# Projection products of full-precision operands, made as three products of split operands

### What does this kernel compute?

```python
xn = layernorm(x)                                  # x: (32, 256, 128) f32
q, k, v = (xn @ W + b for W, b in ((Wq, bq), (Wk, bk), (Wv, bv)))   # D = 128, 16 heads of 8
q_norm = sum(abs(q), per head)
_, index = top_k(q_norm, 27)                       # 27 queries of each head attend, causally
...
attn = scatter(softmax(q[index] @ k.T * scale) @ v, index) @ Wo + bo
x_hyper = project_to_ball(xn @ Wp + bp)
dist = arccosh(1 + 2 * |x_hyper - c|^2 / ((1 - |x_hyper|^2) (1 - |c|^2)))   # 8 centroids
top_v, top_i = top_k(-dist, 2)                     # the two experts of a token
out = x + attn + sum(softmax(top_v) * expert[top_i](xn))   # experts: 128 -> 512 -> 128, gelu
```

### What was edited?

The turned rows are rounded to fp32r by ScalarE's copy (`xn_hi`), and VectorE subtracts that from `ps_xt` for the remainder (`xn_lo`). The weights are split once, at the start of the stage. Each product becomes three: high by high, high by low, low by high. TensorE waits for VectorE's subtraction (`xt_parted`) where it waited for ScalarE's copy.

```diff
@@ buffers
-        xn_t = s.sb("xn_t", [P, 2, T])
+        xn_hi = s.sb("xn_hi", [P, 2, T], F32R)
+        xn_lo = s.sb("xn_lo", [P, 2, T], F32R)
+        w_hi = s.sb("w_hi", [D, NP + D], F32R)
+        w_lo = s.sb("w_lo", [D, NP + D], F32R)
@@ VectorE
+            def part_w(cols, w):
+                v.tensor_copy(w_hi[:, cols], w).then_inc(w_hi_copied, 1)
+
+            def low(b):
+                i = b.mod(2)
+                v.wait_ge(xt_copied, b.upto())
+                if b.after(2):
+                    v.wait_ge(projected, b.upto(lag=2))
+                v.tensor_tensor(xn_lo[:, i, :], ps_xt[:, i, :], xn_hi[:, i, :].bitcast(F32), ALU.subtract).then_inc(xt_parted, 1)
...
+            part_w(slice(0, NP), k.w_proj[:, :])
+            part_w(slice(NP, NP + D), k.wk[:, :])
             for j in range(3):
                 moments(first.plus(j), nothing, nothing)
+            v.wait_ge(w_hi_copied, 2)
+            v.tensor_tensor(w_lo[:, 0:NP], k.w_proj[:, :], w_hi[:, 0:NP].bitcast(F32), ALU.subtract)
+            v.tensor_tensor(w_lo[:, NP:NP + D], k.wk[:, :], w_hi[:, NP:NP + D].bitcast(F32), ALU.subtract).then_inc(w_parted, 1)
+            low(first)
@@ VectorE, in each step, behind moments(b+3) and the rankings, ahead of the choices and sums(b-2)
+                if b.plus(1).exists:
+                    low(b.plus(1))
@@ TensorE, turn(b)
-                    pe.wait_ge(xt_copied, b.upto(lag=1))
+                    pe.wait_ge(xt_parted, b.upto(lag=1))
@@ TensorE, ahead of the first step, and in each step
+            pe.wait_ge(w_parted, 1)
...
-                pe.wait_ge(xt_copied, b.upto())
                 if b.after(2):
                     pe.wait_ge(kept, b.upto(lag=2))
+                pe.wait_ge(xt_parted, b.upto())
                 for c in range(TC):
-                    pe.matmul(ps_pr[i][:, c, 0:NP], k.ones_bf[0:3, :], k.bias3[:, 0:NP], start=True, stop=False)
-                    pe.matmul(ps_pr[i][:, c, 0:NP], xn_t[:, i, c * P:(c + 1) * P], k.w_proj[:, :], start=False, stop=True)
-                pe.matmul(ps_k[i][:, :], k.wk[:, :], xn_t[:, i, :], start=True, stop=True).then_inc(projected, 1)
+                    col, pr = slice(c * P, (c + 1) * P), ps_pr[i][:, c, 0:NP]
+                    pe.matmul(pr, k.ones_bf[0:3, :], k.bias3[:, 0:NP], start=True, stop=False)
+                    pe.matmul(pr, xn_hi[:, i, col], w_hi[:, 0:NP], start=False, stop=False)
+                    pe.matmul(pr, xn_hi[:, i, col], w_lo[:, 0:NP], start=False, stop=False)
+                    pe.matmul(pr, xn_lo[:, i, col], w_hi[:, 0:NP], start=False, stop=True)
+                pe.matmul(ps_k[i][:, :], w_hi[:, NP:NP + D], xn_hi[:, i, :], start=True, stop=False)
+                pe.matmul(ps_k[i][:, :], w_hi[:, NP:NP + D], xn_lo[:, i, :], start=False, stop=False)
+                pe.matmul(ps_k[i][:, :], w_lo[:, NP:NP + D], xn_hi[:, i, :], start=False, stop=True).then_inc(projected, 1)
@@ ScalarE
-                act.activation(xn_t[:, i, :], ps_xt[:, i, :], ACT.Copy).then_inc(xt_copied, 1)
+                act.activation(xn_hi[:, i, :], ps_xt[:, i, :], ACT.Copy).then_inc(xt_copied, 1)
```

More of the change, by code:

```diff
@@ L354, in project @@
             "x_tposed", "xt_copied", "projected", "kept"))
-        (shift_made, squared, summed, qn_tposed, qn_copied, topped, idx_stored, idx_loaded, idx_tposed, measured, chosen, hot_ready, ranked,
+        (shift_made, squared, summed, qn_tposed, qn_copied, topped, idx_stored, idx_loaded, idx_tposed, measured, chosen, w_hi_copied, w_parted, xt_parted, hot_ready, ranked,
          place_links, rad_links, rad_made, root_made) = (s.sem(n) for n in (
             "shift_made", "squared", "summed", "qn_tposed", "qn_copied", "topped", "idx_stored", "idx_loaded", "idx_tposed", "measured", "chosen",
-            "hot_ready", "ranked", "place_links", "rad_links", "rad_made", "root_made"))
+            "w_hi_copied", "w_parted", "xt_parted", "hot_ready", "ranked", "place_links", "rad_links", "rad_made", "root_made"))
         block = stack.enter_context(nc.Block())
```

### What does the profiler show before the change?

How to read it: one execution, slowest core, us unless ns; L and a number is a source line. 1 busy time by engine, 2 the same in 40 slices (tenths; PEclk the granted TensorE clock), 3 DMA queues, 4 the chain that set the end, 5 groups by cost and what they waited for, 6 DMA issues and landing times. The chain is left out here.

```text
span 708.9 us, 16027 instructions
## 1 busy us (share of the span) xinstructions
PE 550.0 (78%) x4766; PEld 429.8 (61%) x4766; DVE 461.1 (65%) x1431; ACT 459.6 (65%) x1226; POOL 415.6 (59%) x518
## 2 busy tenths in 40 slices
PE   1699998108478788888774099999999998989980
PEld 0344443005355556565552099999999998989970
DVE  3345777774365666655561068888888797878881
ACT  0599997004377777767772087887877887778760
POOL 4367778940466666666666216666556265665664
PEclk9999999555799999989995579999999999999995
DMA  1377777415766665556541457347545446554440
GB/s 50 99 230 227 210 217 235 160 28 180 186 182 190 146 159 156 163 161 163 143 139 60 131 206 225 109 117 235 182 145 170 146 117 213 171 162 125 144 155 19
DMA packets 103844, 110.82 MB, mean 156 GB/s; under 512 B 13134, under 2 KB 87057, under 8 KB 103755
## 3 DMA queue, kind: packets, MB, share of 16 engines
q1 hardware_dynamic: 93642, 88.64, 44.4%
q0 software_dynamic: 10112, 21.14, 8.4%
HBM read 68.02 MB, written 43.53 MB: 157 GB/s over the span
## 5 line engine op out<-in xcount | busy, mean ns | idle before, releaser
L1487 ACT ACTIVATE experts_h<-experts_ps_h,experts_w 128x256 f32<-128x256 f32 x312 | 129.4, 466 | 52.7 <-PE experts_ps_h L1428 20.3
L1408 POOL DMA_INDIRECT partial_scratch<-experts_y_rows,experts_dest x78 | 83.6, 1072 | 79.9 <-DVE experts_y_rows L1533 50.4
L1404 POOL DMA_INDIRECT out<-experts_y_rows,experts_dest x78 | 84.3, 1080 | 59.0 <-DVE experts_y_rows L1533 29.5
L1426 PE MATMUL experts_ps_h<-experts_x_hi,experts_w 128*128 128x256 f32 x312 | 96.2, 308 | 14.3 <-issue 7.5
L1512 DVE TENSOR_TENSOR experts_h_lo<-experts_h,experts_h_hi 128x512 fp32r<-128x512 f32 x156 | 101.5, 685 | 8.1 <-ACT experts_h_hi L1492 6.1
L1492 ACT ACTIVATE experts_h_hi<-experts_h 128x512 fp32r<-128x512 f32 x156 | 98.6, 632 | 4.9
L1426 PE MATMUL experts_ps_y<-experts_h_hi,experts_w 128*128 128x256 f32 x312 | 94.5, 303 | 2.0 <-issue 1.4
L1140 ACT ACTIVATE attend_probs<-attend_ps_s,attend_minus_max 108x256 f32<-108x256 f32 x128 | 59.7, 480 | 53.0 <-DVE attend_minus_max L1037 52.8
L1428 PE MATMUL experts_ps_h<-experts_x_hi,experts_w 128*128 128x256 f32 x312 | 89.0, 285 | 0.0
L1427 PE MATMUL experts_ps_h<-experts_x_lo,experts_w 128*128 128x256 f32 x312 | 88.8, 285 | 0.0
L1428 PE MATMUL experts_ps_y<-experts_h_hi,experts_w 128*128 128x256 f32 x312 | 87.6, 281 | 0.0
(11 more groups left out here) (204 smaller groups left out, 1329.5 us busy)
## 6 DMA issues: line engine op xcount, KB each, us to landing
experts_rows<-rows_a_scratch SPq DMA_DIRECT2D x39, 258.0 KB
experts_w<-w_scratch SPq DMA_DIRECT2D x18, 516.0 KB
experts_w<-w_scratch SPq DMA_DIRECT2D x18, 512.0 KB
w_scratch<-project_w_split SPq DMA_DIRECT2D x16, 512.0 KB, 4.2
attend_idx_row<-idx_scratch SPq DMA_DIRECT2D x32, 216.0 KB
experts_rows<-rows_b_scratch SPq DMA_DIRECT2D x39, 130.0 KB
experts_partial<-partial_scratch SPq DMA_DIRECT2D x39, 128.0 KB
early_x_in<-in_L_attn_x SPq DMA_DIRECT2D x16, 256.0 KB, 3.1
```

The costliest lines, as they stand in the source:

```text
L1404: g.indirect_dma_start(out=out_d, out_offset=bass.IndirectOffsetOnAxis(ap=dest[:, r, h_:h_ + 1], axis=0), in_=y_rows[:, r, h_, :], in_offs ...
L1408: g.indirect_dma_start(out=k.partial_dram[:, :], out_offset=bass.IndirectOffsetOnAxis(ap=dest[:, r, h_:h_ + 1], axis=0), in_=y_rows[:, r, ...
L1426: pe.matmul(out, w_hi, m_hi, start=start, stop=False)
L1487: last = act.activation(h[:, i, c, :], ps_h[i][:, c, :], ACT.Gelu, bias=bias[:, n, c:c + 1])
```

### What were the times without the change?

| | |
|---|---|
| time, median of 3 runs | 712.38 us (710.53 to 713.99) |
| the profiled execution's own time | 710.69 us |
| its span in the trace | 708.9 us |
| TensorE busy over the span | 550.0 us (78%) |
| VectorE busy | 461.1 us (65%) |
| ScalarE busy | 459.6 us (65%) |
| GpSimd busy | 415.6 us (59%) |
| busy TensorE, VectorE, ScalarE, GpSimd of the 20 us from 90 to 110 us | 19.71, 14.90, 18.37, 15.34 us |
| `w_proj` product, mean of one instruction | 557 ns, 128 instructions for 64 products |
| key product, mean of one instruction | 382 ns, 64 instructions for 32 products |

### Faster or slower?

The edit cost 0.55% of the run time.

The change made the kernel slower. The changed kernel took 719.03 us (median of 28 runs), the kernel before 713.92 us in the same sessions; the ratio is 1.0055, with a 95% interval of 1.0034 to 1.0077, or about 4 us. The ratio compares fast runs alone, so it is smaller than that of the two medians, which lie 5.1 us apart. The profiled execution took 717.65 us, with a span of 715.9 us (before: 710.69 and 708.9 us).

What follows compares the result with a forecast made beforehand. TensorE was taken to bound the projection stage, with ScalarE next, limiting the gain to 7.5 us; less 3.6 us for VectorE's last steps and splitting the weights, net 3.9 us, giving 708.5 us, range 704 to 713.5 us.

Steps and rivals of the forecast that it cites:

- TensorE sets the pace: Projection stage before the change: TensorE bounds it, at 2.89 us a batch, about 92 us for 32 batches.
- A batch would need 2.1 us of TensorE: Projection stage: with three rounded products a chunk takes 0.74 instead of 1.12 us, so TensorE needs about 2.1 us a batch.
- The distance of 0.18 us: Projection products: estimated spacing of rounded products at 392 columns, scaled from 0.11 to 0.12 us at 256 in the experts stage.
- ScalarE would hold the batch at 2.65 us: Projection stage: ScalarE, 92% busy, limits the gain to 0.24 us a batch, at most 7.5 us over 32 batches.
- VectorE's subtraction of 0.4 us: Projection stage: the half-size subtraction costs VectorE about 0.4 us a batch, raising its work from 2.15 to 2.55 us mid-stage.
- give back 3 us in the last steps: End of projection stage: VectorE has no room, so some five batches run at about 3.3 us, losing 3 us.
- Splitting the weights for some 0.6 us: Ahead of the projection stage's first batch: splitting the weights costs perhaps 0.6 us.
- The step that failed: Sum for the projection stage: 7.5 us gained less 3.6 us of costs, net 3.9 us, with no term for the clock.
- The strongest way to the other side: Sixteen later projection batches: TensorE loses 0.4 us each waiting for VectorE, 6.4 us, ending near 715.6 us; no separate chance given.

### Why was the prediction wrong?

It said 708.5 us, faster by some 4 us; the kernel became about 4 us slower. The main cause is a clock that the prediction took for granted. In both traces of the changed kernel TensorE's clock fell to half for about 10 us within the last twelve batches of the projection stage; a batch then took 4.50 instead of 2.78 us. By the count of batches that is an estimated 3.3 to 3.9 us of the 4.0 us between the twelve batches' 40.37 us and their 36.35 before. Over all stages the changed kernel spent 138 us at half clock in the mean of its runs, the kernel before 128. With four short extra products in each step, which only keep TensorE busy, the clock stayed at 1.00 in the stage, the time at half clock over all stages came back to 129 us, the twelve batches took 36.68 us, and the kernel came to 1.0009 of the time before (0.9968 to 1.0051). The traces and the clocks show the cause; the times alone don't prove it, as this interval and that of the changed kernel (1.0034 to 1.0077) overlap. The subtraction has its part: without it, and without the low parts of the rows, the kernel came to 0.9977 of the time before (0.993 to 1.0023), an interval that lies wholly under that of the changed kernel.

Point by point:

- "TensorE sets the pace" before the change: right. It was busy 36.06 of the 36.35 us of those batches, and that steady work is what went with the change.
- A batch would need 2.1 us of TensorE. This term was mis-sized: it took 2.56 us. The distance of 0.18 us, scaled from the experts stage, holds only from the second rounded product to the third (75.42 to 75.59 us). From the bias product to the first, put at 0.2 without a row for it, it is 0.26, from the first to the second 0.29, from the third to the next bias product 0.27 us. A chunk takes 0.99 us, not 0.74. A pace read inside a long row of equal products was carried to a short row of mixed ones.
- ScalarE would hold the batch at 2.65 us, 0.24 us less than before. Nearly right where the clock was full: 2.78 us against 2.92 (35.00 / 12) between ScalarE's copies of the turned rows of batches 3 and 15, a gain of 1.7 us for twelve batches where the estimate gives 2.9.
- VectorE's subtraction of 0.4 us: right, 0.424 us measured. That it would give back 3 us in the last steps is at most right in kind: put alone into the kernel before, it delayed the last copy of turned rows by 3.2 us in one trace, but only 1.7 of them in the last twelve batches, all at full clock; its total time, 1.0023 (0.9989 to 1.0058), doesn't settle it.
- Splitting the weights for some 0.6 us, a term that no row stood behind: near, as the first copy of turned rows came 0.7 us later (24.4 us against 23.7).
- The step that failed: the gain was summed at an unchanged clock. With less to do for a batch, TensorE paused (busy 37.98 of the 40.37 us of the last twelve batches, where it had been busy 36.06 of 36.35). Near 80 us the subtraction of batch 18 stood behind moments that waited for their input, TensorE stopped for 1.41 us, and a microsecond later its clock was at half. The prediction used the granted clock in none of its terms, though the profile before showed 1.00 beside a TensorE that was busy throughout; in the changed kernel the clock was 0.50 for 10.2 us.
- The strongest way to the other side named TensorE's waits for VectorE, at 715.6 us. The waits were there, 5.5 us at six transposes, but in the traces most of the loss is the slower clock after them; that this way ended close to the measured loss is in part luck, as it had no term for the clock. With the subtraction left out the clock still fell in the one trace, to a mean of 0.83 over the last twelve batches, after pauses of 0.70 us and less; so these waits aren't needed for a fall. Placed first in VectorE's list the subtraction made the kernel 2.06% slower than before, so neither of the two places tried was free.

The Trainium skill, in "TensorE: Matmul & The Clock Gate", section "A second HAM failure mode: psum-queue depth-cycling", tells of a kernel in which short idle times between groups of matmuls come often enough that the clock swings between its two levels; its median matmul kept the full-clock time, and throughput was lost to the clock's falls and rises. The changed kernel's trace agrees: pauses of 0.70 us at 73.8 and 1.41 us at 79.8 stand ahead of the 10.2 us at half clock.

What stays open: which pauses bring the clock down, and how the loss divides between the clock and the wait that precedes it. With the subtraction first in VectorE's list, pauses of up to 1.60 us left TensorE at full clock up to about 117 us. With the subtraction left out the ratio is 0.9977 (0.993 to 1.0023), with extra products 1.0009, with both 1.002 (0.9992 to 1.0048); these don't add up to separate shares. Each stage time comes from one trace of its kernel, two for the changed one. At the start of the stage the changed kernel lost 2.2 us by ScalarE's copy of the turned rows of batch 3 in one trace and 0.3 us in the other. The bias products first took the 0.33 us of full clock at 34.82 and at 30.30 us there, against 29.68 us before the change; why that time differs is not shown.

### What carries over to other kernels?

Work taken from a TensorE that is busy throughout can cost its clock: before summing such a gain, see which engine comes next and how far TensorE would then stand idle, and give a stretch at half clock a chance and a price. The price comes from rows at that level (here 4.50 against 2.78 us a batch). A new join of two engines belongs where both lists have slack, and the pace of products is to be read from a row of the same mixture, not from a row of equals.

### What was not expected of the hardware?

The clock fell after pauses of only 0.70 and 0.56 us in the kernel without the subtraction, and did not fall after a single pause of 0.98 us at 68.5 us in the kernel with extra products, nor after pauses of 0.83, 0.90 and 1.60 us from 69 to 84 us in the kernel with the subtraction first in VectorE's list. With extra products and no subtraction the clock rose late, in the one execution traced: TensorE was busy 26.87 of the 27.00 us from 24 to 51 us, and yet the bias products took 0.50 us, those of half clock, up to 50.20 us and 0.33 us from 51.56 us on; a batch took 4.93 us meanwhile (45.27 to 50.20). The window's clock column says 1.00 there, so the duration of a known product is the safer sign near the start.
